# A graph layer on eight cores: the stores of six output tiles issued between the last tile's loads

## The edit

The one store of tiles 0 to 5 behind all loads is replaced by six stores of 128 KB. The store of tile t is issued behind load t + 1 of tile 7, for t = 0 to 5, after a wait for tile t to be final. The last two of the nine loads follow behind them, then the stores of tiles 6 and 7 as before. The last wait counts eight stores instead of three.

```diff
                 else:
                     sp.wait_ge(s_last[k - WINDOW], 16)
                 sp.dma_start(last_in[:, first:first + length], cols_from(("last", k))).then_inc(s_last[k], 16)
-
-            stores = ((0, TILES - 2), (TILES - 2, TILES - 1), (TILES - 1, TILES))
+                if 1 <= k < TILES - 1:
+                    t = k - 1
+                    sp.wait_ge(s_final, t + 1)
+                    sp.dma_start(out[t], x_own[:, t, :]).then_inc(s_out, 16)
+
+            stores = ((TILES - 2, TILES - 1), (TILES - 1, TILES))
             for first, end in stores:
                 sp.wait_ge(s_final, end)
                 sp.dma_start(out[first:end].rearrange("t p f -> p t f"), x_own[:, first:end, :]).then_inc(s_out, 16)
-            sp.wait_ge(s_out, 16 * len(stores))
+            sp.wait_ge(s_out, 16 * TILES)
```

## What the kernel has to compute

```python
def layer(input_features, adj, W, b):
    A = (adj != 0).astype(input_features.dtype)
    hidden = input_features @ W + b
    deg = jnp.sum(A, axis=0)
    return A @ hidden / deg[:, None]

# x: (8192, 256) float32, adj: (8192, 8192) float32
h = jnp.maximum(_layernorm(x, axis=-1), 0.0)
x = x + layer(h, adj, W, b)
```

## Where the time went without the edit

| what | value |
|---|---|
| median of 2 runs | 222.95 us |
| the profiled execution, its own time | 222.9 us |
| its span, slowest of 8 cores (220.0 to 221.8) | 221.8 us |
| busy over the span: PE, DVE, ACT | 154.0, 154.5, 81.1 us |
| DMA over the span | 72.77 MB, 328 GB/s |
| SyncE issues the nine loads of tile 7 (L276) | 200.93 to 213.43 us |
| SyncE issues the store of tiles 0 to 5, then of 6 and 7 (L281) | 213.52 to 220.42 us |
| tiles 0 to 5 final (end of L462) | 202.04, 204.06, 205.39, 207.61 us, the last two by 209.29 us |
| tiles 6 and 7 final | 214.23 and 220.01 us |

### Its profile

How to read it: one execution, slowest core, us unless ns; L and a number is a source line. 1 busy time by engine, 2 the same in 40 slices (tenths; PEclk the granted TensorE clock), 3 DMA queues, 4 the chain that set the end, 5 groups by cost and what they waited for, 6 DMA issues and landing times.

```text
span 221.8 us, 2514 instructions; the slowest of 8 cores (220.0 to 221.8 us)
## 1 busy us (share of the span) xinstructions
PE 154.0 (69%) x688; PEld 72.2 (33%) x688; DVE 154.5 (70%) x336; ACT 81.1 (37%) x147; POOL 36.6 (17%) x23
## 2 busy tenths in 40 slices
PE   0006999999999999899679999999985930000000
PEld 0002444444444444344234444444434820000000
DVE  0266987694875887577389768985777786786654
ACT  0064752751635365064123505505004000007774
POOL 1003422203033031121303213052100000000000
PEclk9999999999999999999969999999999996555555
DMA  4999999999999999999999999999999999999994
GB/s 144 286 328 326 349 353 329 349 337 343 353 344 332 365 322 350 338 301 325 350 340 340 352 341 340 344 343 346 349 341 341 346 319 313 332 336 339 338 340 158
DMA packets 12319, 72.77 MB, mean 328 GB/s; under 512 B 1297, under 2 KB 2450, under 8 KB 4498
## 3 DMA queue, kind: packets, MB, share of 16 engines
q1 hardware_dynamic: 12160, 72.36, 96.3%
q10 hardware_dynamic: 146, 0.26, 0.6%
HBM read 71.57 MB, written 1.05 MB: 327 GB/s over the span
## 4 chain that ended last, share of the span: by engine, by line
DMA 79%; issue 9%; DVE 9%; ACT 1%; SPq 1%; DVEq 0%; ACTq 0%
DMA adj_ring<-rows 51%; DMA adj_ring<-cols 25%; DMA h_parts<-cols 3%; DVE mask L417 2%; DVE flags L432 2%; DVE newt L402 1%; DVE stats L384 1%; ACT own_flags L359 1%; DVE veps L394 1%; SPq L252 0%; DVE mv L391 0%; DVE mask L481 0%; DVE rstd L407 0%; DVE newt L405 0%; DVE x_own L462 0%
## 5 line engine op out<-in xcount | busy, mean ns | idle before, releaser
L561 PE MATMUL ps_z<-mask,h_parts 128*128 128x512 fp8e5 x512 | 119.3, 388 | 1.2 <-POOL h_parts L292 1.2
L561 PEld LDWEIGHTS ps_z<-mask,h_parts 128*128 128x128 f16 x512 | 50.8, 99 | 65.1 <-issue 7.1
L417 DVE TENSOR_SCALAR mask<-adj_ring 128x2048 uint8<-128x2048 f32 x32 | 48.9, 1527 | 24.7 <-DMA adj_ring<-rows 24.7
L432 DVE TENSOR_SCALAR_CACHE_REDUCE flags<-adj_ring 128x2048 uint8<-128x2048 f32 (+1 forms) x24 | 48.2, 2018 | 13.3 <-DMA adj_ring<-cols 13.1
L292 POOL TENSOR_TENSOR h_parts<-h_full,h_parts 128x1024 f16<-128x1024 f32 x16 | 35.9, 2242 | 118.7 <-ACT h_parts L321 118.7
L550 PE MATMUL ps_count<-mask,ones 128*128 128x512 fp8e5 x128 | 33.8, 387 | 21.1 <-DVE mask L417 21.1
L310 ACT ACTIVATE h_full<-x_ring,shift,rstd 128x256 f32<-128x256 f32 x56 | 29.1, 589 | 38.8 <-DVE shift L410 38.8
L359 ACT ACTIVATE own_flags<-mask 128x1024 bf16<-128x1024 fp8e5 (+2 forms) x14 | 14.1, 1007 | 34.7 <-DVE mask L473 32.8
L550 PEld LDWEIGHTS ps_count<-mask,ones 128*128 128x128 f16 x128 | 12.3, 98 | 37.0 <-issue 23.1
L384 DVE BATCH_NORM_STATS2 stats<-x_ring 128x6 f32<-128x256 f32 x56 | 19.6, 413 | 0.0
L321 ACT ACTIVATE h_parts<-h_full 128x1024 f16<-128x1024 f32 x16 | 16.9, 1057 | 1.9
(11 more groups left out here) (30 smaller groups left out, 48.1 us busy)
## 6 DMA issues: line engine op xcount, KB each, us to landing
adj_ring<-rows SPq DMA_DIRECT2D x32, 1024.0 KB, 23.4
adj_ring<-cols SPq DMA_DIRECT2D x21, 1024.0 KB, 19.5
x_ring<-x SPq DMA_DIRECT2D x7, 1024.0 KB, 25.8
adj_ring<-cols SPq DMA_DIRECT2D x7, 512.0 KB, 8.0
h_parts<-cols SPq DMA_DIRECT2D x5, 512.0 KB, 7.3
x_own<-x SPq DMA_DIRECT2D x1, 1024.0 KB, 8.2
out<-x_own SPq DMA_DIRECT2D x1, 768.0 KB, 4.9
h_parts<-cols SPq DMA_DIRECT2D x2, 256.0 KB, 6.2
```

The costliest lines, as they stand in the source:

```text
L417: nc.vector.tensor_scalar(mask[:, g:g + ROW_GROUPS, :].rearrange("p g r -> p (g r)"), adj_ring[:, n % SLOTS, 0:ROW_GROUPS * R], 0.0, float ...
L432: last = nc.vector.tensor_scalar(flags[:, n % 2, at:at + length], adj_ring[:, k % SLOTS, at:at + length], 0.0, None, ALU.not_equal, ALU.ad ...
L561: last = nc.tensor.matmul(ps_z[fh][ih][:, :], h_part[:, h_slot(g), fh * P:(fh + 1) * P], moving(g, ih), start=(g == 0 and h_part is h_hi), ...
```

## Timing with the edit

Change in run time: +1.1%.

The kernel after took 225.46 us (median of 11 runs, 225.05 to 227.03), the kernel before 223.06 us beside it (10 runs). The ratio is 1.0113, 95% interval 1.0091 to 1.0134: slower by 2.5 us (2.0 to 3.0). The profiled execution took 225.67 us; its slowest core, core 4, spans 224.6 us.

What follows compares the result with a forecast made beforehand. DMA engines were taken to bound the end. Bounds of 0.5 us (last load) and 1.2 us (load 4), at most 2.3 us, led to 1.1 us: 222.95 + 1.1 = 224.0 us, 8 in 10 between 222.6 and 225.3 us.

Steps and rivals of the forecast that it cites:

- the direction and the waits: End of kernel: DMA engines bound the time, SyncE's added waits cost nothing, kernel slower by 1.1 us; within 2% 0.96.
- the discount for what had "already been paid": Last load: about 0.6 MB of stores already moved before it landed, so it loses about 0.5 us instead of 2.3 us.
- which load would carry the loss: Tile 7's load 4, on which ScalarE's row of sums hangs: three stores now ahead, 0.39 MB at 336 GB/s, 1.2 us.
- The way to no slowdown: Last loads: mixed traffic faster (381 against 327 GB/s), stores fill gaps, small loads meet fewer stores: 222.5 us; no separate chance.

## Review

### Why the prediction was wrong in its size

**The main cause.** The forecast was 224.0 us, 1.1 us slower than the kernel before; the kernel became 2.5 us slower (225.46 us). It did so because 0.79 MB of stores now stand in the DMA queue ahead of loads that the end waits for, and those loads pay for nearly all of it. With one 768 KB store put ahead of the last two loads and nothing else in between, the kernel lost 2.0 us, with the last load's flight (from its issue to its landing) up from 4.19 to 6.25 us. With the same bytes as six stores, all behind the loads, it lost nothing (ratio 1.0003). The sum is bytes over the rate of this stretch: 0.79 MB at 336 GB/s is 2.3 us.

**Right: the direction and the waits.** The forecast said that the DMA engines bound the end, that the added waits of SyncE for final tiles cost nothing, and that the kernel becomes slower by less than 2%. The added wait shows no time in the trace, and the loss is 1.1%. The end does wait for DMA, but the mean busy share of the 16 engines is not the measure of it there: on the slowest core after the change the share is 1.07 in the microsecond up to 218 us, 0.79 in the next and 0.06 to 0.13 from 219 us on, while the last load lands at 220.86 us. What bounds the last 2 us is one engine or a few that have the most left to do.

**Wrong: the discount for what had "already been paid".** The forecast first had 2.3 us and then cut it. In the kernel before, about 0.6 MB of store packets moved before the last load landed, so it took these bytes as something that the loads already waited for, which left 0.5 us for the last load. This is the step that failed. With the store of tiles 0 to 5 left out altogether, which would have had to give the 1.5 to 1.8 us of these bytes back, the time stayed (223.70 against 223.56 us, ratio 1.0005), and so did the flight of the last load (4.11 against 4.19 us). The packets seen early were moved by engines that had finished their share of the loads. A load lands only when the last engine has done its share: without the store the DMA share in the microsecond of the landing was 0.09, one or two of 16 engines. Work queued behind the loads fills the idle engines; work queued ahead of them is in front of the slowest one too.

The slowest core after the change shows that engine at work. The last packets of its loads, eight of 2 KB of the last load but one and then eight of 1 KB of the last, came one behind the other at a share of 6.6 to 6.8% of the 16 engines, where one alone is 6.3%. At the 24 GB/s that it moved with packets of 1 KB, its sixteenth of a 768 KB store, 48 KB, would take it 2.0 us. That is an estimate, and it comes out near the 2.06 us by which the last load's flight grew with that store ahead of it.

The Trainium skill's page "DMA: Bandwidth & Descriptors" states in its section "Queues, rings and completion order" that on each engine descriptors are consumed in ring order, and in "Why a DMA increments its semaphore by 16 and not by 1" that the engines of one transfer finish independently and the semaphore counts them. The runs agree: nothing lost with the bytes behind the loads, 2.0 us with the same bytes ahead of them. The trace doesn't name the single engine, so that it is the same one on every core and in every run is argued, not shown.

**Half right: which load would carry the loss.** The forecast let the loss go through load 4 of the last tile's nine (0 to 8) and ScalarE's row of sums behind it, and put it at 1.2 us. Load 4 did land 1.18 us later, as a mean of eight cores. But the last load landed 2.2 us later, and the end hangs on that one: it was issued 0.72 us later and flew 1.50 us longer. In the trace after, the chain of waits goes through load 2, whose landing lets load 7 go, and through load 7 itself, on all eight cores. Load 8, the last, waits for load 3. Two stores stand ahead of load 3 (0.26 MB at 336 GB/s, 0.78 us) and four more between it and the last load (0.52 MB, 1.56 us), which is near the measured split.

**The way to no slowdown.** The forecast's strongest case against itself was that mixed stores and loads move faster. The rate after did reach 398 GB/s for a microsecond, against 383 before, but the loads did not land earlier for it.

**What stays open.** The cost does not go by bytes everywhere. With only the stores of tiles 0 to 2 between the loads the kernel lost 1.9 us (1.5 to 2.2), where 0.39 MB give 1.2; with only those of tiles 3 to 5 it lost 1.0 us (0.4 to 1.5), and with 384 KB ahead of the last two loads 1.3 us (0.8 to 1.7). The 0.7 us that the first of these cost beyond its bytes came with a rate of 290 instead of 343 GB/s in a stretch of 2.5 us, with the engines busy. Why is not settled. The order in the queue does decide between a loss and none, as the same bytes ahead of and behind the loads show.

### What to carry to other kernels

When the end waits for the last of a row of loads, put stores that nobody waits for behind all of them in the queue, even when their data are ready early and the queue has places free: there they use engines that have run out of loads. Price bytes moved ahead of an awaited load at the full bytes over the rate of the stretch. Here that came within 0.3 us of the measured cost four times, the change itself among them, and once the cost was 0.7 us higher. Packets of a later transfer seen ahead of a landing are no proof that the landing waited for them; what the slowest engine still had in front is what counts, and a DMA share near one sixteenth just ahead of a landing gives it away.

### What was not expected of the hardware

The engines do not finish together. With only tile 6's 128 KB store behind the last loads, the DMA share of one core was 0.90, 0.59, 0.56 and 0.09 in the four microseconds up to the last landing. As a mean of the eight cores of that run it was 0.84 from 14.5 to 15 us after the issue of load 0, then 0.48, 0.15 and 0.07 in the next half microseconds, and the last load landed at 16.4 us. So a load's last share comes about 1 us after most engines have run out of work. The Trainium skill's page "DMA: Bandwidth & Descriptors" says in "Latency and other measured facts" that engines 7 and 15 are usually slower than the others in traces, and ties this to the software path of issuing. All transfers of this stretch were on the hardware queue (q1 hardware_dynamic), and no row here names the engine that trails, so no run here shows whether it is one of these two. The second surprise is that a 768 KB store added to these microseconds, at 345 to 383 GB/s in all, did not slow the trailing loads by anything that can be measured (flight 4.19 us with it, 4.11 us without).
